# Recurrent step of a gated cell: gate inputs added in PSUM by TensorE, tanh of the cell taken with a bias, four gates turned together

**Profile.** The page is one execution under the profiler, slowest core; times in us unless marked ns, Lnnn a source line. Parts: engine busy times, 40 slices in busy tenths (PEclk is TensorE's granted clock), DMA queues, the critical chain, the costliest instruction groups (busy, mean ns, idle before and its releaser), DMA issues.

```text
span 4774.4 us, 118664 instructions
## 1 busy us (share of the span) xinstructions
PE 4313.0 (90%) x48148; PEld 2136.0 (45%) x48148; DVE 2083.9 (44%) x8065; ACT 1419.9 (30%) x4685; POOL 349.2 (7%) x314
## 2 busy tenths in 40 slices
PE   9878898999999888999999888788889988799998
PEld 7445555444444333444443333333335745555554
DVE  6324213455555444555555444544441524611111
ACT  0010111344444222444444222245541511111111
POOL 0000000000000222000000221012210000000000
PEclk9898899999999999999999999999999989889999
DMA  2000102300000000000000000000002411111111
GB/s 70 27 31 28 42 27 80 106 20 0 0 0 0 2 1 5 0 0 0 0 0 0 1 2 5 0 1 1 1 16 71 88 38 66 37 44 61 57 59 37
DMA packets 46348, 122.15 MB, mean 26 GB/s; under 512 B 24956, under 2 KB 32915, under 8 KB 35657
## 3 DMA queue, kind: packets, MB, share of 16 engines
q1 hardware_dynamic: 36490, 99.00, 6.1%
q0 software_dynamic: 9776, 22.00, 2.4%
HBM read 105.79 MB, written 14.92 MB: 25 GB/s over the span
## 4 chain that ended last, share of the span: by engine, by line
PE 66%; DVE 19%; issue 8%; ACT 6%; DVEq 0%; POOL 0%; ACTq 0%; POOLq 0%
PE PS L654 30%; PE PS L927 29%; DVE ls_turn L1803 6%; ACT ls_gate L1268 3%; DVE ls_pr L1813 2%; DVE ls_act L1808 2%; PE PS L740 2%; DVE ls_gate L1818 2%; DVE ls_hid L1825 2%; PE PS L1024 1%; PE PS L685 1%; ACT ls_th L1272 1%; ACT AH L1290 1%; ACT AH L1293 1%; PE PS L1074 1%
## 5 line engine op out<-in xcount | busy, mean ns | idle before, releaser
L927 PE MATMUL PS<-BUF,ls_hid 128*1 128x256 f32 x40000 | 2275.8, 379 | 266.8 <-DVE ls_hid L1825 266.8
L927 PEld LDWEIGHTS PS<-BUF,ls_hid 128*1 128x1 f32 x40000 | 954.7, 83 | 1516.9 <-DVE ls_hid L1825 672.6
L1803 DVE STREAM_TRANSPOSE ls_turn<-PS 128x256 f32<-128x256 f32 x1250 | 562.9, 450 | 677.8 <-PE PS L927 677.4
L654 PE MATMUL PS<-ring,BUF 128*125 128x512 f32 (+1 forms) x1440 | 619.0, 588 | 23.2 <-DVE BUF L1588 5.8
L654 PE MATMUL PS<-BUF,ring 128*128 128x512 f32 (+1 forms) x2176 | 597.2, 436 | 2.3 <-ACT BUF L1169 1.4
L1268 ACT ACTIVATE ls_gate<-ls_act 128x8 f32<-128x8 f32 x1250 | 261.8, 209 | 917.4 <-DVE ls_act L1808 908.4
L654 PEld LDWEIGHTS PS<-BUF,ring 128*128 128x128 f32 x2176 | 331.6, 192 | 274.4 <-issue 272.3
L654 PEld LDWEIGHTS PS<-ring,BUF 128*125 128x125 f32 x1440 | 270.4, 190 | 352.9 <-issue 333.1
L1272 ACT ACTIVATE ls_th<-ls_gate 128x2 f32<-128x2 f32 x1250 | 254.1, 203 | 454.5 <-DVE ls_gate L1818 454.5
L1813 DVE SCALAR_TENSOR_TENSOR ls_pr<-ls_gate 128x4 f32<-128x4 f32 x1250 | 204.2, 163 | 345.7 <-ACT ls_gate L1268 345.7
L1177 ACT ACTIVATE BUF<-PS,cols 128x625 f32<-128x625 f32 x146 | 114.0, 782 | 689.6 <-PE PS L654 686.7
(11 more groups left out here) (294 smaller groups left out, 2800.8 us busy)
## 6 DMA issues: line engine op xcount, KB each, us to landing
cell_bias<-BUF SPq DMA_DIRECT2D x5, 2441.4 KB
BUF<-cell_bias POOLq DMA_DIRECT2D x5, 2441.4 KB, 14.8
ring<-in_L_wo SPq DMA_DIRECT2D x11, 1024.0 KB, 4.9
ring<-in_L_wi SPq DMA_DIRECT2D x8, 1024.0 KB, 4.9
ring<-in_L_wg SPq DMA_DIRECT2D x8, 1024.0 KB, 4.9
ring<-in_L_wout SPq DMA_DIRECT2D x8, 1024.0 KB, 4.9
BUF<-in_L_wh SPq DMA_DIRECT2D x4, 1024.0 KB, 10.0
ring<-in_L_w SPq DMA_DIRECT2D x4, 1024.0 KB, 5.0
```

Of the source, the lines that this page charges most:

```text
L654: ins = nc.tensor.matmul(out, a, b, start=(j == 0), stop=(j == len(terms) - 1))
L927: ins = nc.tensor.matmul(ls_sum[f][32 * q:32 * q + 1, :].rearrange("p (j n) -> p j n", j=4), ls_hid[:, c:c + 1], ls_half[:, q, c, :, f, :] ...
L1803: V.transpose(ls_turn[:, 8 * f:8 * f + 8, 1:33], ls_sum[f].rearrange("p (g n) -> p g n", g=8)).then_inc(ls_turned[f], 1)
```

**Starting point.**

| what | value |
|---|---|
| median of 3 executions | 4773.76 us (4773.35 to 4776.15) |
| the profiled execution's own time, and its span | 4776.09 us, 4774.4 us |
| mean granted TensorE clock, as a share of full speed | 0.971 |
| busy share: TensorE matmul, VectorE, ScalarE, GpSimd | 90%, 44%, 30%, 7% |
| recurrent matmuls (L927) | 40000 records, 2275.8 us busy, 29% of the chain that ended last |
| turn (L1803), 1250 times | 450 ns each, 6% of the chain |
| recurrent matmuls begin, the last of them end | 863.51 us, about 3551 us |
| one step, with or without ranking | 4.25 us |
| TensorE idle ahead of the recurrent matmuls: plain step, step with ranking | 0.62 us, 0.21 us |

**Computes.**

```python
def step(carry, x_t):
    h_prev, c_prev = carry
    combined = jnp.concatenate((x_t, h_prev), axis=1)
    f_t = jax.nn.sigmoid(combined @ W_f + b_f)
    i_t = jax.nn.sigmoid(combined @ W_i + b_i)
    c_tilde = jnp.tanh(combined @ W_c + b_c)
    c_t = f_t * c_prev + i_t * c_tilde
    o_t = jax.nn.sigmoid(combined @ W_o + b_o)
    h_t = o_t * jnp.tanh(c_t)
    return ((h_t, c_t), h_t)
_, hs = jax.lax.scan(step, (h0, c0), jnp.swapaxes(x, 0, 1))
```

**Modification.** The inputs' part of the gates is now computed in rows and split into three bfloat16 parts (high, middle, low) whose sum is the float32 value; they go to HBM and come back as tiles that hold 40 to 42 steps with three partitions for each step. In a step, TensorE first seeds the sums: eight bfloat16 matmuls with a column `picked` of zeros and ones as stationary side pick the three rows of the step and start the accumulation; then the recurrent matmuls add to it. The sums alternate between two sets of PSUM banks by the step's parity. ScalarE copies `picked` for the next step, between the cell of half 0 and the gates of half 1. `gather` is gone: the tanh reads the turned sums. The cell's tanh is taken from the two products, with one as the bias, in two instructions of one column; the new cell is made beside it and halved later. The hidden vector is written column by column, and TensorE waits for columns. The gates' order is o, i, f, c. VectorE now turns half 1 after writing half 0 of the hidden vector. In the ranking passes the two instructions of ScalarE are put after two different steps. The scaling of the weights moves from VectorE to ScalarE, and an instruction that brings the tanh table back stands ahead of the last loop.

```diff
+GX_FROM = (0, 40, 80, 120, 160, 202, 244, 286, 326, 366, 406, 448, 490, 532, 574, 616, N)
+GX_STEPS = 42
+GX_TILES = len(GX_FROM) - 1
+GX_BASE = GX_FROM[:-2] + (N - GX_STEPS,)
+GX_LEN = tuple(b - a for a, b in zip(GX_FROM[:-2], GX_FROM[1:-1])) + (GX_STEPS,)
+GX_HOMES = 14
...
-        ls_gx = BUF[:, 6 * 2560:6 * 2560 + 16 * N].rearrange("p (g n) -> p g n", g=16)
         ls_half = ls_w.rearrange("p q c (j f n) -> p q c j f n", j=4, f=2)
-        ls_sum = [PS[:, 0, 512 * f:512 * f + 256] for f in range(2)]
+        ls_sum = [[PS[:, 2 * u, 512 * f:512 * f + 256] for f in range(2)] for u in range(2)]
+        gx_bias = BUF[:, 15360:15360 + 4 * D]
+        gx_x = BUF[:, 17408:17408 + 4 * D].rearrange("p (u n) -> p u n", u=4)
+        gx_parts = [BUF[:, 19456 + 3072 * u:22528 + 3072 * u].bitcast(BF16).rearrange("p (k n) -> p k n", k=3)
+                    for u in range(2)]
+        gx_at = [10752 + 1024 * g for g in range(4)] + [15360 + 1024 * g for g in range(GX_HOMES - 4)]
+        gx_tile = [BUF[:, gx_at[g % GX_HOMES]:gx_at[g % GX_HOMES] + 1024].bitcast(BF16).rearrange(
+            "p (j u q n) -> p q u j n", j=4, u=4, q=4) for g in range(GX_TILES)]
+
+        def gx_load(eng, g, signal):
+            k = 3 * GX_LEN[g]
+            eng.dma_start(BUF[:, gx_at[g % GX_HOMES]:gx_at[g % GX_HOMES] + 1024].bitcast(BF16)[0:k, :],
+                          gx_d[GX_BASE[g]:GX_BASE[g] + GX_LEN[g], :, :].rearrange("t k c -> (t k) c")).then_inc(signal, 16)
 
 
...
+                def gate_inputs():
+                    for t in range(NT):
+                        sp.wait_ge(*made("L1f.gxlow", 4 * t + 4))
+                        sp.dma_start(gx_d[t * R:(t + 1) * R, :, :], gx_parts[t % 2][0:R, :, :]).then_inc(gx_out[t % 2], 16)
+                        if t == 0:
+                            sp.wait_ge(gx_out[0], 16)
+                            for g in range(3):
+                                gx_load(sp, g, gx_first)
+                    sp.wait_ge(gx_out[0], 48)
+                    sp.wait_ge(gx_out[1], 32)
+                    for g in range(3, GX_HOMES):
+                        gx_load(sp, g, gx_rest)
...
-                pe.wait_ge(*evacd("L1f.xnT"))
-                for j, gname in enumerate("ifoc"):
+                for gname in "oifc":
                     pe.wait_ge(*weight_ready("L1_wx_" + gname))
-                    dense_cols(f"L1f.gx{j}", lx, weight("L1_wx_" + gname), KC)
-                pe.wait_ge(*evacd("L1f.gx3"))
+                for t in range(NT):
+                    pe.wait_ge(*evacd("L1f.xnT", t))
+                    for j, gname in enumerate("oifc"):
+                        o = begin("L1f.gx", 4 * t + j)
+                        mm_all(o[0:R, 0:D], [(lx[:, c, t * R:(t + 1) * R], weight("L1_wx_" + gname)[:, c, :])
+                                             for c in range(KC)]).then_inc(tile_full, 1)
+                pe.wait_ge(*evacd("L1f.gx"))
                 pe.wait_ge(*made("L1f.scaled"))
                 pe.wait_ge(*made("sort.offs", 1))
                 pe.wait_ge(*made("sort.consts"))
-                pe.wait_ge(*evacd("sort.deg"))
-                pe.wait_ge(ls_h[1], 1)
-
-                def step(t):
-
-                    def half(f, chunks):
-                        for c in chunks:
-                            for q in range(4):
-                                ins = nc.tensor.matmul(ls_sum[f][32 * q:32 * q + 1, :].rearrange("p (j n) -> p j n", j=4),
-                                                       ls_hid[:, c:c + 1], ls_half[:, q, c, :, f, :],
-                                                       start=(c == 0), stop=(c == KC - 1))
+                pe.wait_ge(ls_blank, 4)
+
+                def step(t, u, g):
+
+                    def seed(f):
+                        k = 3 * GX_LEN[g]
+                        for q in range(4):
+                            nc.tensor.matmul(ls_sum[u][f][32 * q:32 * q + 1, :], picked[0:k, :],
+                                             gx_tile[g][0:k, q, 2 * f:2 * f + 2, :, :].rearrange("p u j n -> p j u n"),
+                                             start=True, stop=False, skip_group_check=True)
+
+                    def add(f, c):
+                        for q in range(4):
+                            ins = nc.tensor.matmul(ls_sum[u][f][32 * q:32 * q + 1, :].rearrange("p (j n) -> p j n", j=4),
+                                                   ls_hid[:, c:c + 1], ls_half[:, q, c, :, f, :],
+                                                   start=False, stop=(c == KC - 1), skip_group_check=True)
                         return ins
-                    pe.wait_ge(ls_h[0], t + 1)
-                    half(0, (0, 1))
-                    half(1, (0,))
-                    pe.wait_ge(ls_h[1], t + 1)
-                    half(0, (2, 3)).then_inc(ls_full[0], 1)
-                    half(1, (1, 2, 3)).then_inc(ls_full[1], 1)
+                    pe.wait_ge(ls_picked, t + 1)
+                    seed(0)
+                    seed(1)
+                    pe.wait_ge(ls_h[0], t * 2 + 1)
+                    add(0, 0)
+                    pe.wait_ge(ls_h[0], t * 2 + 2)
+                    add(0, 1)
+                    add(1, 0)
+                    pe.wait_ge(ls_h[1], t * 2 + 1)
+                    add(0, 2)
+                    pe.wait_ge(ls_h[1], t * 2 + 2)
+                    add(0, 3).then_inc(ls_full[0], 1)
+                    add(1, 1).then_inc(ls_used, 1)
+                    add(1, 2)
+                    add(1, 3).then_inc(ls_full[1], 1)
...
+                def steps(a, b):
+                    for lo, hi, g in stretches(a, b):
+                        gx_ready(lo, g)
+                        with pe.Fori(0, (hi - lo) // 2) as it:
+                            for u in range(2):
+                                step(it * 2 + (lo + u), u, g)
+                        if (hi - lo) % 2:
+                            step(hi - 1, 0, g)
...
+                    for lo, hi, g in stretches(t0, t0 + 2 * ET):
+                        gx_ready(lo, g)
+                        with pe.Fori(0, (hi - lo) // 4) as it:
+                            for u in range(2):
+                                chunk = ET * k + (lo - t0) // 2 + u + 1
+                                for v in range(2):
+                                    step(it * 4 + (lo + 2 * u + v), v, g)
+                                    if v == 0:
+                                        pe.wait_ge(rk_hot, it * 2 + chunk)
+                                        rank_add(tri, u).then_inc(rk_cum, 1)
+                                    else:
+                                        pe.wait_ge(rk_pos, it * 2 + chunk)
+                                        rank_add(rest, u).then_inc(rk_all, 1)
 
...
+                for i in range(4 * NT):
+                    t, j = i // 4, i % 4
+                    if t >= 2 and j == 0:
+                        act.wait_ge(gx_out[t % 2], 16 * (t // 2))
+                    act.wait_ge(*evacd("L1f.gx", i))
+                    make(nc.scalar.activation(gx_parts[t % 2][0:R, 0, D * j:D * j + D], gx_x[0:R, i % 4, :], ACT.Copy),
+                         "L1f.gxhi")
+                    if i:
+                        gx_mid(i - 1)
+                    if i == 8:
+                        act.wait_ge(wh_in, 64)
+                    if 8 <= i < 16 and i % 2 == 0:
+                        q = (i - 8) // 2
+                        make(nc.scalar.activation(ls_w[:, q, :, 0:384], ls_w[:, q, :, 0:384], ACT.Copy, scale=0.25), "L1f.scaled")
+                        make(nc.scalar.activation(ls_w[:, q, :, 384:512], ls_w[:, q, :, 384:512], ACT.Copy, scale=0.5), "L1f.scaled")
+                gx_mid(4 * NT - 1)
...
                 def gates(f, t):
-                    act.wait_ge(ls_pre[f], t + 1)
-                    nc.scalar.activation(ls_gate[:, f, 0:8], ls_act[:, f, :], ACT.Tanh).then_inc(ls_sig[f], 1)
+                    act.wait_ge(ls_turned[f], t + 1)
+                    nc.scalar.activation(ls_gate[:, f, 0:8], ls_turn[:, f, :, 0], ACT.Tanh).then_inc(ls_sig[f], 1)
 
                 def cell(f, t):
-                    act.wait_ge(ls_cell[f], t + 2)
-                    nc.scalar.activation(ls_th[:, f, :], ls_gate[:, f, 8:10], ACT.Tanh, scale=0.5).then_inc(ls_tanh[f], 1)
+                    act.wait_ge(ls_prod[f], t + 1)
+                    for c in range(2):
+                        nc.scalar.activation(ls_th[:, f, c:c + 1], ls_pr[:, f, c:c + 1], ACT.Tanh, scale=0.5,
+                                             bias=ls_pr[:, f, 2 + c:3 + c]).then_inc(ls_tanh[f], 1)
 
                 def keep(t):
-                    act.wait_ge(ls_h[1], t + 2)
+                    act.wait_ge(ls_h[1], t * 2 + 4)
                     nc.scalar.activation(ls_out[:, :, bass.ds(t, 1)].rearrange("p c o -> p (c o)"), ls_hid[:, :],
                                          ACT.Copy).then_inc(ls_kept, 1)
-                act.wait_ge(*evacd("L1f.gx3"))
```

(203 more changed lines are left out.)

15 lines of the change are left out of this document (9 added, 6 removed), and 9 rows, old and new, of tables (MADE, TILES, WEIGHTS).

**After the run.** New time over old: 0.9953, so close to no change.

The changed kernel takes 4753.2 us (median of 6 executions, 4750.27 to 4755.76) against 4773.73 us of the kernel before, timed beside it: a ratio of 0.9953, with a 95% interval of 0.9943 to 0.9963. That is 20.5 us faster, where 74 us were forecast. The profiled execution took 4753.13 us, with a span of 4751.4 us.

The account below looks back on a forecast made before the run. The prediction took the recurrent loop's chain through VectorE and ScalarE as the bound, TensorE having slack. A step of about 4.15 us for 4.26 saves 69 us over 625 steps, less a few us ahead; forecast 4700 us, range 4590 to 4800.

Parts of the forecast that it names:

- two links: Loop's VectorE and ScalarE chain: drops the gather (about 0.20 us) and the instruction ahead of the cell's tanh (about 0.20).
- the term for the copy: ScalarE in the loop: copy of `picked` runs from 1.16 to 1.37 us after the turn, seen by TensorE at 1.43.
- the way to a slower kernel: Loop: seeds 0.4 us, activations 0.2 us apart, TensorE begins at 2.0, step 4.48, time 4910 us; chance of slower 0.22.
- The seeds: TensorE ahead of the recurrent matmuls: eight matmuls of 256 columns, four at a time, take 0.24 us.
- steps with ranking: Loop steps where TensorE idles only 0.21 us: ranking matmuls end before the copy, so they should gain alike.
- The part of the step that did become shorter: Loop step: the turn of half 0 starts 2.48 us after TensorE began; no change to this was forecast.
- "A few us" ahead of the loop: Ahead of the loop: TensorE does as much as before; splitting the last tile adds a few us.
- 69 us: Loop: recurrent matmuls begin at 1.67 instead of 1.78 us, step about 4.15; 0.11 times 625 gives 69 us.

**Why the prediction was right in direction and wrong in size.**

The change makes the kernel 20.5 us faster, ratio 0.9953 (0.9943 to 0.9963), where 74 us were forecast. The main cause is that the gate inputs did not leave the loop's chain, they changed place on it: what the dropped `gather` (VectorE's adding of the gate inputs) and the earlier tanh of the cell gave, ScalarE's copy of `picked` (the column with which TensorE picks the step's rows) and the seeds (the eight matmuls that put these rows into the sums) took again. The recurrent matmuls begin 1.78 us after the turn of half 0 (VectorE's turning of its sums into columns) with and without the change. The 0.07 us that each step gained came from a wait that fell away ahead of that turn, which the prediction did not have: that the direction came out right is luck.

- That the chain through VectorE and ScalarE would lose two links was right: the cell's tanh was put at 0.92 us after the turn and started at 0.93; the first hidden column was put near 1.27, and VectorE began to write it at 1.26. TensorE did not get to it before the seeds, which began only 1.56 us after the turn.
- The step of the prediction that failed is the term for the copy, which was mis-sized. It was put 0.24 us behind the start of the cell's tanh, from two starts of ScalarE 0.12 us apart, and came 0.39 us behind it. The cell's activations take their bias from SBUF and last 0.287 us each, not 0.21; they and the copy start about 0.20 us apart. With the copy at 1.32 us instead of 1.16, the recurrent matmuls begin at 1.78 us and not at 1.67. The prediction had named activations 0.2 us apart as one half of the way to a slower kernel, and that half came true; the other, seeds that take 0.4 us one after another, did not. The Trainium skill's page "ScalarE: Activation LUTs" (What ACT_TABLE_LOAD costs) states about 280 ns for an activation with a bias pointer and 186 ns without, and an overlap of about 93 ns back to back; this trace agrees, with 287 ns, 189 ns for the copy, and starts 0.20 us apart.
- The seeds were right: 0.24 us forecast, 0.22 measured.
- That steps with ranking would gain like the others, because their ranking matmuls end before the copy, was wrong as a reason. There the recurrent matmuls, the ranking and the seeds fill TensorE: the ranking starts 3.56 us after the recurrent matmuls, the seeds 0.41 later, the next recurrent matmuls 0.22 later, which is 4.19 us without a gap. When the copy alone was put ahead of the cell's tanh, plain steps fell to 4.10 and 4.14 us, where half 1 of the hidden vector holds them, the 320 steps with ranking stayed at 4.18, and the kernel took 4740.9 us, 12 us less than the changed kernel.
- The part of the step that did become shorter was taken as fixed, 2.48 us from the start of the recurrent matmuls to the turn; it became 2.41. In the kernel before, the turn had two waits, for the gate inputs and for the sums, and the one for the sums ran as an instruction of its own 0.07 us ahead of it. With a second wait put back into the changed kernel, on something long done, the step was 4.255 us, the loop 41 us longer, and the kernel took 4797.7 us (two executions near 4791 us, two near 4804), slower than before the change by a ratio of 1.0047 (1.0031 to 1.0064). The wait is not the whole of it: exchanging the two waits in the kernel before gave 4775.3 us, no difference, since there half 1 is turned ahead of the writing of half 0, and with that order the step was 4.248 us for 4.254. So the dropped wait gives nothing under the old order of VectorE, and the rest of the change gives nothing without the dropped wait. That these two alone would do it is not shown: no run put just them into the kernel before.
- "A few us" ahead of the loop were 12.7. The prediction counted the splitting of the last tile, and not the stores of the split parts to HBM. The parts have two buffers, and ScalarE waits 29.0 us in three waits for these stores, which move at about 134 GB/s with the DMA engines 33% busy. With each store of 125 partitions issued as 112 and 13, the waits fell to 6.2 us, the loop started 9.1 us earlier, and the kernel took 4743.1 us; the other 3.6 us are TensorE's longer wait for VectorE just ahead of the loop (5.21 us for 1.64), the few us that were forecast. The Trainium skill's page "DMA: Bandwidth & Descriptors" (Why a DMA increments its semaphore by 16 and not by 1) states that a transfer uses the largest number of engines up to 16 that divides its slowest dimension, which gives 5 of 16 for 125 partitions and 16 for 112; the busy share of 0.33, and of 0.78 with the store split, agree with it.

So 69 us were forecast for the loop, and its profile shows 37.5; 12.7 were lost ahead of it. The forecast of 4700 us also lies 5 us lower than its own sum of 69 us allows, with the few us ahead of the loop still to be added. TensorE's first step of the loop is slow too, 5.16 us for 3.63: it comes after 15.14 us of idle time, and the granted clock is 0.50 of full speed (1.2 GHz) from 870 to 879 us and 1.00 (2.4 GHz) from 880 us on. In the kernel before, TensorE's idle time there is 1.64 us, the clock is 1.00 from 850 to 870 us, and the first step takes 3.63 us.

**What to carry to other kernels.**

When work is taken off a chain and put on another engine, ask what releases it there: the seeds had slack on TensorE in plain steps, but the copy that they need stood behind the very instructions that had been made faster. Sum the whole of an engine's work for each kind of step, not only its idle time against the new work, and expect the next bound close by; here the chain of half 1, TensorE's own work, the copy and the order of VectorE all set bounds between 4.10 and 4.26 us. A store that frees a buffer belongs to the sum too, and its partition count can decide its rate.

**What was not expected of the hardware.**

A second wait ahead of an instruction of VectorE costs 0.07 us where the wait that comes last stands as an instruction of its own, even if the other was satisfied long before: with such a wait put back, the loop of 625 steps took 2674.5 us instead of 2633.2. Exchanging the order of the two waits in the program of the kernel before took these 0.07 us away from the turn, though not from that kernel's step.
